# Cross-attention of a decoder layer: leading and remaining parts of q and k on their own partitions, scores two steps ahead

## The edit

- q_high, q_low, k_high and k_low are four tiles with both heads of a pair on their own 64 partitions each. ScalarE writes the leading part in one instruction, VectorE subtracts for the remaining part straight from PSUM in one instruction. The copies to the other half, q_raw, k_raw and GpSimd's splits are gone.
- The scores are three products of 64 rows (leading x leading, leading x remaining, remaining x leading) in place of two of 128 rows; the matmuls of the two heads alternate. A step has 12 score matmuls where it had 8.
- The scores of a step are made two steps ahead, all in one block after the transposes. The statistics have two buffers.
- GpSimd scales both heads. One reciprocal covers both.
- Each of a pair's four projection pieces (Q, K, memories, V) goes through bank 7 in a step of its own.
- ScalarE copies the output of a step at the start of the next step. The hardware loops are unrolled.

```diff
-        q_high = [sb(f"q_high{k}", [P, 2, S], F32R) for k in range(2)]
-        q_low = [sb(f"q_low{k}", [P, 2, S], F32R) for k in range(2)]
-        k_split = [sb(f"k_split{k}", [P, 2, KEYS], F32R) for k in range(2)]
-        q_raw, k_raw = sb("q_raw", [P, S]), sb("k_raw", [P, S])
+        q_high = [sb(f"q_high{k}", [P, S], F32R) for k in range(2)]
+        q_low = [sb(f"q_low{k}", [P, S], F32R) for k in range(2)]
+        k_high = [sb(f"k_high{k}", [P, KEYS + M], F32R) for k in range(2)]
+        k_low = [sb(f"k_low{k}", [P, KEYS + M], F32R) for k in range(2)]
...
-            def split(pg, k, j):
-
-
-                pool.wait_ge(a_pj, pg * A_PJ + (A_Q if j == Q else A_K))
+            def normalise(u):
+
+                pool.wait_ge(v_rcb, u + 1)
                 for h in range(2):
-                    if j == K or h == 1:
-                        pool.wait_ge(g_pj, pg * G_PJ + (j + h))
-                    stand_alone(pool, "pool")
-                    if j == Q:
-                        out, raw, high = q_low[k][OWN[h], h, :], q_raw, q_high[k][OWN[h], h, :]
-                    else:
-                        out, raw, high = k_split[k][OTHER[h], h, TOKENS[h]], k_raw, k_split[k][OWN[h], h, TOKENS[h]]
-                    pool.tensor_tensor(out, raw[OWN[h], :], high.bitcast(F32), ALU.subtract).then_inc(g_pj, 1)
-                pool.wait_ge(g_pj, pg * G_PJ + (j + 2))
+                    row = prob_b[u % 2][:, h, :]
+                    pool.tensor_scalar(row, row, stat_b[:, u % 2, 2, h:h + 1], 1.0, ALU.mult,
+                                       ALU.mult).then_inc(g_nb, 1)
...
-            def piece(pg, k, j):
-
+            def piece(pg, j):
+
+                k = pg % 2
                 act.wait_ge(pe_pj, pg * 4 + (j + 1))
                 if j == Q:
-                    act.activation(q_raw[:], bank[:, 7, :], ACT.Copy, scale=SCALE_B).then_inc(a_pj, 1)
-                    for h in range(2):
-                        act.activation(q_high[k][OWN[h], h, :], bank[OWN[h], 7, :], ACT.Copy,
-                                       scale=SCALE_B).then_inc(a_pj, 1)
+                    act.activation(q_high[k][:], bank[:, 7, :], ACT.Copy, scale=SCALE_B).then_inc(a_pj, 1)
                 if j == K:
-                    copy(k_raw[:], bank[:, 7, :], a_pj)
-                    for h in range(2):
-                        copy(k_split[k][OWN[h], h, TOKENS[h]], bank[OWN[h], 7, :], a_pj)
+                    copy(k_high[k][:, M:M + S], bank[:, 7, :], a_pj)
...
-                act.wait_ge(pe_pvb, u + 1)
-                p = slot // T % NP if slot is not None else pg - pg_row[0]
-                copy(outT_b[:, bass.ds(p, 1), it * P:(it + 1) * P], bank[:, 6, 0:P].unsqueeze(1), a_ob)
...
+            def piece(pg, j):
+
+                k, row = pg % 2, pg // NP
+                if j == Q:
+                    if pg > 0:
+                        pe.wait_ge(a_pj, pg * A_PJ)
+                    pe.wait_ge(ld_pair[k], (pg // 2 + 1) * 64)
+                    project(pg, Q)
+                if j == K:
+                    pe.wait_ge(v_pj, pg * V_PJ + V_Q)
+                    project(pg, K)
                 if j == MEM:
-                    memories = ctxT[:, row * M:(row + 1) * M]
-                    pe.matmul(bank[:, n, 2 * P:2 * P + M], w_pair[k][:, 3, :], memories, start=True, stop=True)
-                    pe.matmul(bank[0:M, n, 3 * P:4 * P], memories, w_pair[k][:, 3, :], start=True,
-                              stop=True).then_inc(pe_pj, 1)
-                if j == Q:
-                    if not first:
-                        pe.wait_ge(a_pj, pg * A_PJ)
-                    pe.wait_ge(ld_pair[k], pg * 32 + (2 - k) * 32)
-                    project(pg, k, row, 0, n)
-                if j == K:
-                    pe.wait_ge(a_pj, pg * A_PJ + A_Q)
-                    project(pg, k, row, 1, n)
+                    pe.wait_ge(v_pj, pg * V_PJ + V_K)
+                    pe.matmul(bank[:, 7, 0:M], w_pair[k][:, 3, :], ctxT[:, row, 0, :], start=True, stop=True)
+                    pe.matmul(bank[0:2 * M, 7, P:2 * P], ctxT[:, row, :, :].rearrange("p a m -> p (a m)"),
+                              w_pair[k][:, 3, :], start=True, stop=True).then_inc(pe_pj, 1)
                 if j == V:
-                    if tiles[0] == 0:
-                        pe.wait_ge(a_pj, pg * A_PJ + A_K)
-                    for t in tiles:
-                        last = pe.matmul(bank[:, n, t * P:(t + 1) * P], xnT[row][:, t * P:(t + 1) * P],
+                    pe.wait_ge(v_pj, pg * V_PJ + V_PJ)
+                    for t in range(T):
+                        last = pe.matmul(bank[:, 7, t * P:(t + 1) * P], xnT[row][:, t * P:(t + 1) * P],
                                          w_pair[k][:, 2, :], start=True, stop=True)
-                    if tiles[-1] == T - 1:
...
-            def scores_b(pg, k, it, h, u=None):
-
-                if h == 0 and u is not None:
-                    pe.wait_ge(a_expb, u * 2 + 1)
-                if it == 0 and h == 0:
-                    pe.wait_ge(v_pj, pg * V_PJ + V_PJ)
-                    pe.wait_ge(g_pj, pg * G_PJ + G_PJ)
+                    last.then_inc(pe_pj, 1)
+
+            def scores_b(u):
+
+                pg, k, it = u // T, u // T % 2, u % T
+                if u > 0:
+                    pe.wait_ge(a_expb, u * 2)
+                if it == 0:
+                    pe.wait_ge(v_pj, pg * V_PJ + V_MEM)
+                tile = slice(it * P, (it + 1) * P)
+                terms = ((q_high, k_high), (q_high, k_low), (q_low, k_high))
                 for c in range(2):
-                    for q in (q_high, q_low):
-                        last = pe.matmul(bank[:, 2 * h + c, 0:KH], q[k][:, h, it * P:(it + 1) * P],
-                                         k_split[k][:, h, c * KH:(c + 1) * KH], start=(q is q_high), stop=(q is q_low))
-                last.then_inc(pe_sb, 1)
+                    for n, (q, key) in enumerate(terms):
+                        for h in range(2):
+                            keys = slice(KEY0[h] + c * KH, KEY0[h] + (c + 1) * KH)
+                            last = pe.matmul(bank[:, 2 * h + c, 0:KH], q[k][OWN[h], tile], key[k][OWN[h], keys],
+                                             start=(n == 0), stop=(n == 2))
+                            if c == 1 and n == 2:
+                                last.then_inc(pe_sb, 1)
...
-                next_scores(0)
...
+            def unit(u):
+
+                pg, k, it = u // T, u // T % 2, u % T
+                if u == 0:
+                    evacuated(NB * NTR - 2)
+                    evacuated(NB * NTR - 1)
+                    pe.wait_ge(v_oa, 3 * NB * G)
                 for h in range(2):
-                    if slot == 0 and h == 0:
-                        evacuated(NB * NTR - 2)
-                        evacuated(NB * NTR - 1)
-                        pe.wait_ge(v_oa, 3 * NB * G)
-                    pe.wait_ge((g_nb, v_nb)[h], u + 1)
-                    if h == 1 and slot != 0:
-                        pe.wait_ge(a_ob, u)
-                    stand_alone(pe, "pe")
+                    pe.wait_ge(g_nb, 2 * u + h + 1)
                     for c in range(T):
-                        last = transpose_to(bank[:, 4 + h, c * P:(c + 1) * P], prob_b[it % 2][:, h, TOKENS[h].start + c * P:TOKENS[h].start + (c + 1) * P])
-                    if h == 1 and it == 0 and (slot is None or slot < NB * NU - T):
-                        piece(pg + 1, 1 - k, (slot + T) // NU if slot is not None else row, MEM, 6)
+                        last = transpose_to(bank[:, 4 + h, c * P:(c + 1) * P],
+                                            prob_b[u % 2][:, h, TOKENS[h].start + c * P:TOKENS[h].start + (c + 1) * P])
                     if h == 1:
-                        last = transpose_to(bank[0:2 * M, 6, P:2 * P], prob_b[it % 2][:].rearrange("p h n -> p (h n)")[:, S:S + 2 * M])
+                        if u > 0:
+                            pe.wait_ge(a_ob, u)
+                        last = transpose_to(bank[0:2 * M, 6, P:2 * P],
+                                            prob_b[u % 2][:].rearrange("p h n -> p (h n)")[:, S:S + 2 * M])
                     last.then_inc(pe_trb, 1)
-                    if slot == 0 and h == 0:
-                        pe.wait_ge(a_pj, A_PJ + A_Q)
-                        wo_a(1)
-                    if slot == NU and h == 1:
-                        pe.wait_ge(a_pj, (NP + 1) * A_PJ + A_Q)
-                        pe.wait_ge(a_ob, NU)
-                        for t in range(T):
-                            for p in range(NP):
-                                last = pe.matmul(bank[:, 7, t * E:(t + 1) * E], outT_b[:, p, t * P:(t + 1) * P],
-                                                 xwo_sb[:, p, :], start=(p == 0), stop=(p == NP - 1))
-                        last.then_inc(pe_wob, 1)
-                next_scores(1)
-                if slot == 0:
+
+                if u + 2 < NB * NU:
```

(126 more changed lines are left out.)

219 lines of the change are left out of this document (74 added, 145 removed).

## The computation

```python
def xattn(x, memories, ln_g, ln_b, Wq, Wkv, Wm, Wo, bo):   # 16 heads of 64; b=2, n=512, m=32
    xn = layernorm(x) * ln_g + ln_b
    q = split_heads(xn @ Wq)
    k, v = [split_heads(t) for t in split(xn @ Wkv, 2)]
    mem = split_heads(memories @ Wm)
    k = concatenate([k, mem], axis=2)                        # 544 keys
    v = concatenate([v, mem], axis=2)
    attn = softmax(einsum('bhid,bhjd->bhij', q, k) * 64 ** -0.5)
    return merge_heads(einsum('bhij,bhjd->bhid', attn, v)) @ Wo + bo

x = layernorm(x + causal_attention_with_relative_bias(x, ...))   # 16 heads of 8
x = layernorm(x + xattn(x, ctx, ...))                            # the change is in here
x = layernorm(x + switch_ffn(x, ...))                            # top-1 of 8 experts, capacity 128
```

## Where the time went without the edit

| what | value |
|---|---|
| median of 3 runs (lowest, highest) | 672.92 us (667.3, 674.33) |
| profiled execution, its own time | 673.33 us |
| its span in the trace | 671.6 us |
| TensorE busy | 577.0 us (86%) |
| TensorE weight loads | 461.2 us (69%) |
| VectorE busy | 418.0 us (62%) |
| ScalarE busy | 321.0 us (48%) |
| GpSimd busy | 245.1 us (36%) |
| mean granted TensorE clock | 0.922 of full speed |
| chain that ended last | PE 52%, DVE 26%, ACT 10%, issue 5%, DMA 4% |

### Its profile

The page is one execution under the profiler, slowest core; times in us unless marked ns, Lnnn a source line. Parts: engine busy times, 40 slices in busy tenths (PEclk is TensorE's granted clock), DMA queues, the critical chain, the costliest instruction groups (busy, mean ns, idle before and its releaser), DMA issues.

```text
span 671.6 us, 12560 instructions
## 1 busy us (share of the span) xinstructions
PE 577.0 (86%) x4471; PEld 461.2 (69%) x4471; DVE 418.0 (62%) x1107; ACT 321.0 (48%) x841; POOL 245.1 (36%) x256
## 2 busy tenths in 40 slices
PE   4779999998999998698898888988888988889993
PEld 2767777777766765577786767877677867779651
DVE  3224544458556446877777787665767677776257
ACT  1234344444344543465565656643556666565132
POOL 4424323235433320523432454323244334541123
PEclk9569999999999999988898999879879999999878
DMA  4755500000000000000000000000000000000001
GB/s 96 86 113 74 71 10 1 1 2 1 1 1 1 17 1 1 17 1 18 17 1 16 16 17 17 1 18 1 17 17 17 0 16 16 1 1 2 1 0 32
DMA packets 19412, 12.33 MB, mean 18 GB/s; under 512 B 2585, under 2 KB 18146, under 8 KB 19362
## 3 DMA queue, kind: packets, MB, share of 16 engines
q1 hardware_dynamic: 18962, 11.52, 9.3%
q10 hardware_dynamic: 400, 0.15, 0.1%
HBM read 10.47 MB, written 1.05 MB: 17 GB/s over the span
## 4 chain that ended last, share of the span: by engine, by line
PE 52%; DVE 26%; ACT 10%; issue 5%; DMA 4%; SPq 1%; POOL 1%; DVEq 0%; POOLq 0%; ACTq 0%
PE bank L615 9%; PE bank L929 7%; PE bank L781 6%; DVE q_high L1095 6%; PE bank L675 6%; PE bank L676 5%; ACT prob_b L507 5%; PE bank L715 4%; DMA q_rep<-q_scratch 4%; DVE stat_b L1099 3%; PE bank L674 3%; PE bank L926 3%; PE bank L958 3%; DVE stat_a L1031 2%; DVE probT_a L1169 2%
## 5 line engine op out<-in xcount | busy, mean ns | idle before, releaser
L486 ACT ACTIVATE prob_a<-bank,stat_a 128x32 f32<-128x32 f32 (+15 forms) x128 | 62.2, 486 | 144.9 <-DVE stat_a L1031 144.7
L1031 DVE TENSOR_REDUCE stat_a<-bank 128x1 f32<-128x32 f32 (+15 forms) x128 | 55.3, 438 | 113.9 <-PE bank L676 113.6
L507 ACT ACTIVATE prob_b<-bank,stat_b 128x544 f32<-128x544 f32 x128 | 90.9, 712 | 68.9 <-DVE stat_b L1099 68.6
L364 POOL TENSOR_SCALAR prob_b<-prob_b,stat_b 128x544 f32<-128x544 f32 x64 | 46.0, 718 | 212.0 <-DVE stat_b L1105 211.3
L1099 DVE TENSOR_REDUCE stat_b<-bank 128x1 f32<-128x544 f32 x128 | 92.0, 719 | 22.3 <-PE bank L781 21.7
L675 PE MATMUL bank<-kT,q_heads 128*128 128x288 f32 (+11 forms) x256 | 78.7, 393 | 13.4 <-POOL q_pos L348 12.9
L781 PE MATMUL bank<-k_split,q_high 128*128 128x272 f32 x256 | 86.2, 353 | 0.0
L615 PE MATMUL bank<-ident,prob_b 128*128 128x128 f32 (+1 forms) x576 | 83.5, 289 | 2.1 <-POOL prob_b L364 1.7
L335 POOL TENSOR_TENSOR q_heads<-qT,head_mask 128x512 f32<-128x512 f32 x32 | 33.7, 1054 | 124.8 <-PE bank L676 122.7
L929 PE MATMUL bank<-probT_b,v_pair 128*64 128x128 f32 x1024 | 75.3, 293 | 0.0
L676 PE MATMUL bank<-toep,q_pos 128*128 128x288 f32 (+11 forms) x256 | 74.6, 376 | 0.0
(11 more groups left out here) (164 smaller groups left out, 1019.3 us busy)
## 6 DMA issues: line engine op xcount, KB each, us to landing
q_rep<-q_scratch SPq DMA_DIRECT2D x8, 256.0 KB
w_pair<-in_L_xattn_Wkv SPq DMA_DIRECT2D x32, 64.0 KB, 2.0
q_rep<-q_scratch SPq DMA_DIRECT2D x8, 192.0 KB
w_pair<-in_L_xattn_Wq SPq DMA_DIRECT2D x16, 64.0 KB, 1.9
w_pair<-in_L_xattn_Wm SPq DMA_DIRECT2D x16, 64.0 KB, 2.0
x_sb<-in_x SPq DMA_DIRECT2D x2, 256.0 KB, 3.3
q_rep<-q_scratch SPq DMA_DIRECT2D x8, 64.0 KB
xwo_sb<-in_L_xattn_Wo SPq DMA_DIRECT2D x1, 512.0 KB
```

What stands on the lines that cost most here:

```text
L364: pool.tensor_scalar(row, row, stat_b[:, 2, 0:1], 1.0, ALU.mult, ALU.mult).then_inc(g_nb, 1)
L486: act.activation(prob_a[gg % 2][:, t, 0:n], bank[:, t, 0:n], ACT.Exp, bias=stat_a[:, 0, gg % 2, t:t + 1], scale=1.0, accum_out=stat_a[:, 1 ...
L507: act.activation(prob_b[i][:, h, :].rearrange("p (c n) -> p c n", c=2), bank[:, 2 * h:2 * h + 2, 0:KH], ACT.Exp, bias=stat_b[:, 0, h:h + 1 ...
L1031: dve.tensor_reduce(stat_a[:, 0, gg % 2, t:t + 1], bank[:, t, 0:GI * (gg % G + 1)], AX.X, ALU.max, negate=True).then_inc(v_maxa, 1)
```

## On the chip

Change in run time: -8.8%.

The median went from 673.62 us to 613.19 us (612.91 to 615.06 in four runs). The ratio is 0.9123, with a 95% interval of 0.9058 to 0.9187: about 60 us less.

A forecast was written before the change was run, and what follows sets the result against it. The prediction took TensorE to bound the kernel where the change acts. It summed 28 (waits) + 16 (scores) - 5 (switching) + 4 (clock) = 43 us saved, so 630 us, between 604 and 662 us in 8 of 10 cases.

The forecast's parts named there:

- the saving on the scores: Score matmuls, cross-attention: twelve of 64 rows, paired halves overlapping, take six slots of 0.12 us; 16 us saved over 64 steps.
- Idle time: Cross stage of some 340 us: TensorE idle about 43 us, waiting on the softmax chain; two thirds, 28 us, recovered.
- clock: TensorE's granted clock: fewer pauses should raise it a little where it is 0.93, worth about 4 us.
- switching: TensorE in cross-attention: switching matmul shapes was estimated to take back 5 us.
- The reason given for the wait: Cross-attention: TensorE waits for maximum, exponential, scaling and copy; VectorE's q casts, 1.4 us each, 14.0 us in 120, go.
- Two steps of lead: Cross-attention scores made two steps ahead: a step's softmax has a whole step to finish, part of the 28 us recovered.

## Looking back

### Why the prediction was right in the sum and wrong in its parts

The forecast was 630 us with 604 to 662, and 613.19 was measured. The direction and the range held. Of the four terms only the saving on the scores was near. Idle time and clock gave 13 and about 15 us more than forecast, and switching took about 16 us in place of 5 (an estimate from one pair, below). The misses partly cancel, so that the sum came within 17 us is in part luck. The reason given for the wait was half right: the forecast named the casts' work, and what held TensorE up was that they collided with GpSimd.

**The main cause.** In the kernel before, VectorE cast q to the other half of the partitions twice for each pair of heads, while GpSimd subtracted for k. A cast took 1.4 us beside GpSimd and 0.42 us alone. In one step of each of fourteen pairs the product with v waited for it, 2.4 us in thirteen of them and 32.2 us in all, and behind eight of these gaps TensorE's clock fell for part of the next step. With the casts left out of the kernel before it took 622.74 us against 670.13, 47 us of the 60, and a pair of heads took 18.0 to 18.1 us, what it takes after the change (18.07); that kernel has the same matmuls and lacks only the casts (a half of the leading part of q stays zero in their place). With the casts kept and GpSimd's subtractions for k held until they were done it took 639.8 us against 672.62, a ratio of 0.9577. So 28 to 33 us of the 60 are the overlap of two engines and what it brings about, not work.

The Trainium skill says why two engines slow each other, in "SBUF — State Buffer", section "SBUF: two separate sides": VectorE and GpSimd share one pair of ports to SBUF; a VectorE instruction in a two-port mode or with two inputs in SBUF needs it, and whichever of the two engines' instructions starts first has it for its whole length, while the other is blocked. The traces agree: GpSimd's subtraction starts first, takes 1.26 to 1.34 us whether a cast lies beside it or not, and each cast beside it ends 0.28 to 0.29 us behind its end, 1.4 us after its own start; alone it takes 0.42 us. The ports themselves show in no trace.

**Idle time: forecast 28 us recovered, measured 41.** The page has 94.6 us of the span without a matmul before and 53.8 after, and all of the difference lies in cross-attention (48.9 us there before, 7.9 after). The forecast named the casts and took two thirds of the cross stage's idle time; nearly all of it went.

**The clock: forecast 4 us, measured near 19.** This is the benefit that was mis-sized most. The kernel with and without the casts has the same matmuls; in six pairs they were busy for 113.9 us with them and 105.6 us without, 1.4 us for each pair. Over fourteen pairs that is an estimate of 19 us. The steps say the same: the step behind the casts took 4.3 us at a granted clock of 1.00, 5.9 us at 0.71 (five times) and 7.4 us at 0.55 (three times), an estimate of 17 us in all. The prediction read the mean clock of 0.93 as a small thing spread evenly, but it was single steps at 0.55 to 0.71 behind a gap.

**Scores: forecast 16 us saved, and in the blocks themselves about that much is saved, but nothing is left of it.** Two matmuls of 64 rows on different halves of the array do take the time of one, 0.12 to 0.13 us. The scores of a step take 0.94 to 0.96 us in two of the four steps of a pair, where two blocks took 0.60 and 0.59 us; in the other two they take 1.15 us, because the projection piece behind them waits 0.13 to 0.14 us besides. In the other order, all of one head and then all of the other, the kernel was 15 us slower.

**Switching: forecast 5 us, measured about as much as the scores save.** TensorE's timeline of the kernel before without the casts, whose matmuls are those of before:

```profile
325.19 1.15 PE L615 MATMUL bank<-ident,prob_b 128*128 128x128 f32 x9
326.09 0.37 PE L781 MATMUL bank<-k_split,q_high 128*128 128x272 f32 x1
...
330.62 0.29 PE L781 MATMUL bank<-k_split,q_low 128*128 128x272 f32 x1
330.75 0.39 PE L743 MATMUL bank<-q_rep 128*128 128x512 f32 x1
330.98 0.40 PE L744 MATMUL bank<-q_rep 128*128 128x512 f32 x1
...
331.53 0.49 PE L926 MATMUL bank<-probTm,vm_pair 64*128 64x128 f32 x2
```

Nine transposes take 0.90 us there (325.19 to 326.09) and 1.13 us after the change (359.77 to 360.90). A projection piece takes 0.78 us there (330.75 to 331.53) and 0.89 us after (361.86 to 362.75). Between the last score matmul and the piece there are 0.13 us there and 0.22 us after; between the first two matmuls of the piece 0.23 and 0.33 us. In the old order the transposes followed score matmuls of the same 128 rows; in the new they follow the product with v, which uses 64 columns, and the scores of 64 rows come between transposes and piece. Summed over the four steps of one pair of heads, at a clock of 1.0 in both: the score blocks take 4.2 us in place of 4.8, the transposes 4.5 in place of 3.7, and the pieces for q and for k 0.1 us more each. The last two are 1.0 us for each pair, an estimate of 16 us for sixteen pairs. That the order of shapes is the cause follows from these places in the program; no run changed it alone. A pair without the casts has one wait of 0.43 us before a product with v that the kernel after does not have, and with that both come to the same 18 us.

The Trainium skill says in "TensorEngine Tiling (Array Packing)", section "Key Properties", that changing the tiling mode drains the array, and gives no time. The traces agree as far as that the two matmuls behind the change from 64 to 128 rows come 0.1 us late each; that a drain is the reason is not shown.

**Two steps of lead** were taken as what recovers the idle time. They are not: the new order with the old tiles took 663.11 us against 670.13. They give slack. The new tiles make VectorE free the bank of the projections. With one step of lead and that subtraction behind the softmax the kernel took 775.99 us; with one step of lead and the subtraction first, 619.82 us. Two casts added to the kernel after cost 13 us.

**The rest.** About 7 us lie between 613.19 us and the 619.82 us of the new tiles with the old order. In the two profiled executions it is 4 us, and 3.5 of them lie in the first pair of heads (23.3 and 26.8 us, at a granted clock of 0.93 and 0.83); no run says why. The profiled tail behind the last step of cross-attention is 45.5 us before and 41.2 us after with the same work, at a clock of 0.70 against 0.90 in its first 14 us. In the run with GpSimd held it was 45.6 us too and in the others 41 to 42 us, so 4 us of the difference between the two profiles may not be the change's.

### What to carry to other kernels

An instruction that takes three times as long in one place as in another is not work but a collision: look at what the other engines do beside it before removing it, since one wait that keeps the two apart may give half of the gain, as it did here. Price a gap on TensorE by the gap and the clock of the step behind it, read from stretches of one step and not from the mean of 70 us. When a bank is freed by another engine than before, look where in that engine's order the freeing instruction stands.

### What the runs showed of the hardware that was not expected

- A cast of 64 x 512 on VectorE between SBUF tiles took 0.42 us alone and 1.4 us beside a GpSimd subtraction of two SBUF tiles; it ended 0.28 to 0.29 us behind the end of the subtraction, and the subtraction took 1.26 to 1.34 us with or without it. Beside the end of a GpSimd scaling it took 0.77 us and ended 0.27 to 0.28 us behind that. Both casts of a pair took 0.87 us when GpSimd was held and 2.83 us when not.
- After 2.4 us without a matmul the granted clock of the next step was 1.00 six times, 0.71 five times and 0.55 three times, in the same place of the same program. Behind the gaps of 0.4 to 0.5 us in the same pairs it stayed at 1.0.
- Matmuls of 64 rows overlap with ones on the other half that stand three places behind them in the program: in the order of one head after the other, three of six pairs still overlapped.
- With scores of 64 rows in front of it, a projection piece of 128 rows started 0.22 us behind the last score matmul and its second matmul 0.33 us later, where with scores of 128 rows it was 0.13 and 0.23 us.
